# Two graph-attention layers on one core: stage seams redone around one shared memory region

**Profiler page.** How to read it: one execution, slowest core, us unless ns; L and a number is a source line. 1 busy time by engine, 2 the same in 40 slices (tenths; PEclk the granted TensorE clock), 3 DMA queues, 4 the chain that set the end, 5 groups by cost and what they waited for, 6 DMA issues and landing times. The chain is left out here.

```text
span 2102.7 us, 79640 instructions
## 1 busy us (share of the span) xinstructions
PE 1916.6 (91%) x30479; PEld 1529.6 (73%) x30479; DVE 1403.2 (67%) x3299; ACT 1117.4 (53%) x1628; POOL 721.2 (34%) x754
## 2 busy tenths in 40 slices
PE   3895999999999589899878999999999999999995
PEld 1453888888888444445447888888888888888884
DVE  4654544454445266778746788888888888888884
ACT  2662222222222143232227778877887788778873
POOL 1000000000000003999984444444444444444440
PEclk9997999999999789899988999999999999999998
DMA  5004444444443354223248899999999999999981
GB/s 185 0 0 170 155 179 165 150 159 181 159 150 116 88 166 118 86 81 102 79 153 305 291 312 323 311 298 313 324 308 303 312 323 311 297 315 325 306 300 42
DMA packets 162246, 434.27 MB, mean 207 GB/s; under 512 B 58931, under 2 KB 63028, under 8 KB 158070
## 3 DMA queue, kind: packets, MB, share of 16 engines
q0 software_dynamic: 64912, 267.42, 37.0%
q1 hardware_dynamic: 92934, 102.93, 15.3%
q10 hardware_dynamic: 4320, 62.92, 8.3%
HBM read 389.02 MB, written 44.18 MB: 206 GB/s over the span
## 5 line engine op out<-in xcount | busy, mean ns | idle before, releaser
L1785 POOL DMA_INDIRECT gt_kv<-key_value_rows,all_key_at x448 | 447.3, 998 | 517.0 <-PE gt_psO L1886 506.3
L616 PE MATMUL ga_psO<-l_emx,ga_colsT 128*128 128x260 f16 x4096 | 485.6, 274 | 0.0
L1918 ACT ACTIVATE gt_kT<-gt_psK 128x1024 f16<-128x1024 f16 x448 | 458.5, 1023 | 14.8 <-PE gt_psK L1833 13.9
L616 PEld LDWEIGHTS ga_psO<-l_emx,ga_colsT 128*128 128x128 bf16 x4096 | 391.5, 97 | 53.0
L1925 ACT ACTIVATE gt_e<-gt_psS 128x512 f32<-128x512 f32 x544 | 325.3, 598 | 186.1 <-PE gt_psS L1866 157.8
L1866 PEld LDWEIGHTS gt_psS<-gt_q,gt_kT 128*128 128x128 f16 x8704 | 329.9, 98 | 75.7 <-issue 8.5
L2019 DVE TENSOR_TENSOR gt_weight<-gt_e,gt_weight 128x512 f16<-128x512 f32 x544 | 373.9, 687 | 3.9
L1866 PE MATMUL gt_psS<-gt_q,gt_kT 128*128 128x64 f16 x8704 | 345.4, 193 | 6.3 <-issue 6.3
L639 ACT ACTIVATE ga_colsT<-ga_psT 128x768 bf16<-128x768 f32 x192 | 141.5, 739 | 383.4 <-PE ga_psT L599 321.7
L1885 PE MATMUL gt_psO<-gt_kv,gt_weight 128*128 128x65 f16 x4352 | 335.9, 193 | 2.4 <-DVE gt_weight L2019 1.7
L1886 PE MATMUL gt_psO<-gt_kv,gt_weight 128*128 128x64 f16 x4352 | 336.5, 193 | 0.0
(11 more groups left out here) (188 smaller groups left out, 2004.3 us busy)
## 6 DMA issues: line engine op xcount, KB each, us to landing
ga_rows<-in_adj ACTq DMA_DIRECT2D x30, 2048.0 KB
key_value_rows<-pj_row SPq DMA_DIRECT2D x32, 516.0 KB, 3.0
gt_q<-query_tiles SPq DMA_DIRECT2D x128, 128.0 KB
l0v_xm<-in_x SPq DMA_DIRECT2D x8, 1024.0 KB
ga_xt<-in_x SPq DMA_DIRECT2D x32, 256.0 KB
x<-ga_x SPq DMA_DIRECT2D x32, 256.0 KB
pj_h<-x SPq DMA_DIRECT2D x8, 1024.0 KB, 6.6
query_tiles<-pj_query SPq DMA_DIRECT2D x64, 128.0 KB, 2.5
```

What stands on the lines that cost most here:

```text
L616: mm = nc.tensor.matmul(psO[:, k, b, 0:sh.GC], colsT[:, k, j * P:(j + 1) * P], emx[:, j, q, b * sh.GC:(b + 1) * sh.GC], start=j == 0 and q ...
L1785: nc.gpsimd.indirect_dma_start(out=kv[:, j, :], out_offset=None, in_=rowD, in_offset=bass.IndirectOffsetOnAxis(ap=key_at[:, T, j:j + 1], a ...
L1918: nc.scalar.activation(kT[:, j % KEYS, :], psK[:, key_bank(j), :], ACT.Copy).then_inc(keys_ready, 1)
```

**Starting point.**

- median of 3 runs: 2102.88 us (2100.94 to 2105.63)
- the profiled execution: 2104.18 us, span 2102.7 us
- PE / PEld busy: 1916.6 us (91%) / 1529.6 us (73%)
- DVE / ACT / POOL busy: 1403.2 us (67%) / 1117.4 us (53%) / 721.2 us (34%)
- mean granted TensorE clock: 0.964 of full speed

**Reference program.**

```python
# layer 0
h = maximum(layernorm(x), 0)
mx = einsum('nf,hfd->hnd', h, W)
t_j = einsum('hnd,hd->hn', mx, a_dst)          # s_i cancels in the softmax
attn = softmax(where(adj > 0, s_i + t_j, -inf))
x = x + concat_heads(einsum('hij,hjd->hid', attn, mx))
# layer 1
h = maximum(layernorm(x), 0)
q, k, v = (einsum('nd,hdk->hnk', h, W) for W in (Wqs, Wks, Wvs))
scores = q @ k.T / 8 + 0.01 * eye - 1e16 * (1 - maximum(adj, eye))
x = x + einsum('hqm,hmk,hko->qo', softmax(scores), v, Wo)
```

**Change tried.** The constants have no stage: `gat_values` builds them on GpSimd beside its own loads. One region `big` of 16384 float32 words per partition holds in turn the values, the adjacency rows, and the weights and first rows of `project`. `gat_values` loads the first two adjacency tiles over values already used and casts one; `gat_attention` loads and splits the three weights and loads and normalises the first group for `project`. In `project` the transposes of the next group stand one by one behind outputs 7 to 10 rather than in a row ahead of output 0, the mean of the first keys is taken beside the first outputs, and `Wo` is split at outputs 40 and 52 rather than at the end. Both flags are raised in the last stage, and one branch stands there. The rest of the fallback is unchanged.

```diff
+def build_constants(nc, sh, c, pool, exponent, filled, ident_ready, cut):
 
     BW = sh.BW
-    with ExitStack() as ctx:
-        s = Scope(nc, ctx, "const")
-        exponent = s.sb("exponent", [P, 16], I16)
-        filled = s.sem("filled")
-        cut = s.sem("cut")
-        block = s.block()
-
-        @block.gpsimd
-        def _(pool):
-            tiles = [(c.ident, 1.0, 0.0), (c.ident_bf, 1.0, 0.0), (c.ident16, 1.0, 0.0),
-                     (c.mask_ident, mask_scale * W_SCALE, 0.0), (c.diag_mask, diag_value, MASKED)]
...
+    for n, (t, on, off) in enumerate(tiles):
+        nc.gpsimd.memset(t[:], on).then_inc(filled, 1)
+        if n == 0:
+            pool.wait_ge(filled, 1)
+            keep_where(t[:], ALU.is_equal, 0, [[-1, P]], 1, off).then_inc(ident_ready, 1)
+    nc.gpsimd.memset(c.ones_bf[:], 1.0)
...
-            load(0, 0)
+            for m in range(CT):
+                sp.dma_start(xm[:, m, :], x[m * P:(m + 1) * P, :]).then_inc(x_first[m], 16)
+            sp.dma_start(adst[:], a_dst.rearrange("(o h) d -> o (h d)", o=1).broadcast_to([P, D])).then_inc(adst_in, 16)
+            sp.sem_inc(x_in[0], 16)
+            for k in range(2):
+                sp.wait_ge(w_in[k], 16 * DC // 2)
             load(0, 1)
             if NC > 2:
                 with sp.Fori(1, NC // 2) as i:
                     for k in range(2):
                         sp.wait_ge(x_in[k], 16 * i)
                         load(i, k)
+            if emx is not None:
+                for k in range(2):
+                    sp.wait_ge(em_ready, NT_COVERED // 2 * (k + 1))
+                    sp.dma_start(pre.rows[:, k, :], adj[k * P:(k + 1) * P, :]).then_inc(adj_in[k], 16)
+                for k in range(2):
+                    sp.wait_ge(adj_in[k], 16)
 
...
-            for k in range(DC):
-                pool.dma_start(w[:, k, :].rearrange("p (h d) -> p h d", h=H),
-                               w0[:, k * P:(k + 1) * P, :].rearrange("h p d -> p h d")).then_inc(w_in, 16)
-            pool.dma_start(adst[:], a_dst.rearrange("(o h) d -> o (h d)", o=1).broadcast_to([P, D])).then_inc(adst_in, 16)
             if emx is not None:
+                build_constants(nc, sh, c, pool, exponent, filled, ident_ready, cut)
                 pool.wait_ge(tmax_ready, 1)
                 nc.gpsimd.partition_all_reduce(tmax_all[:], tmax[:], P, RMAX).then_inc(tmax_spread, 1)
 
...
+            for k in range(DC):
+                act.dma_start(w[:, k, :].rearrange("p (h d) -> p h d", h=H),
+                              w0[:, k * P:(k + 1) * P, :].rearrange("h p d -> p h d")).then_inc(w_in[k // (DC // 2)], 16)
             act.sem_inc(mx_copied, 2)
             act.wait_ge(consts_set, 2)
+            nc.scalar.activation(warm[:], eps[:], ACT.Sqrt)
 
             def std(b):
...
             std(0)
-            act.wait_ge(w_in, 16 * DC)
-            nc.scalar.activation(w16[:, 0, :, 0:D], w[:], ACT.Copy, scale=W_SCALE).then_inc(w_hi, 1)
             act.wait_ge(norm_ready, 1)
             relu_norm(0, 0)
+            for k in range(2):
+                part_of = slice(k * DC // 2, (k + 1) * DC // 2)
+                act.wait_ge(w_in[k], 16 * DC // 2)
+                nc.scalar.activation(w16[:, 0, part_of, 0:D], w[:, part_of], ACT.Copy, scale=W_SCALE).then_inc(w_hi, 1)
             relu_norm(1, 1)
             high(0, 0)
-            std(1)
             chunk_pairs(act, step)
             if emx is not None:
...
+            if emx is not None:
+                pe.wait_ge(ident_ready, 1)
             turn(0, 0)
-            pe.wait_ge(w_ready, 1)
+            pe.wait_ge(w_ready, 2)
...
+                        if first and kc == 0 and m == 0:
+                            statistics(BATCHES[1])
+                            moments(1)
+                        if first and kc == 0 and m == 1:
+                            norms(1)
...
+            def cast_row(piece):
+
+                if piece == 0:
+                    dve.wait_ge(adj_in[0], 16)
+                cols = slice(piece * P * NT // (2 * CT), (piece + 1) * P * NT // (2 * CT))
+                nc.vector.tensor_scalar(pre.rows01[:, 0, cols], pre.rows[:, 0, cols], 0.0, None, ALU.is_gt)
+
+            statistics(BATCHES[0])
+            moments(0)
+            norms(0)
+
+            def product(k):
+                part_of = slice(k * DC // 2, (k + 1) * DC // 2)
+                dve.wait_ge(w_in[k], 16 * DC // 2)
+                nc.vector.tensor_tensor(wprod[:, part_of], w[:, part_of], adst[:].unsqueeze(1).broadcast_to([P, DC // 2, D]), ALU.mult).then_inc(w_prod, 1)
+
+            dve.wait_ge(adst_in, 16)
+            product(0)
+            for k in range(2):
+                part_of = slice(k * DC // 2, (k + 1) * DC // 2)
+                dve.wait_ge(w_hi, k + 1)
+                nc.vector.scalar_tensor_tensor(w16[:, 1, part_of, 0:D], w[:, part_of], W_SCALE, w16[:, 0, part_of, 0:D], ALU.mult, ALU.subtract).then_inc(w_ready, 1)
             low(0, 0)
-            dve.wait_ge(adst_in, 16)
+            product(1)
+            dve.wait_ge(w_prod, 2)
             link = Chain(dve, w_chain)
-            link(nc.vector.tensor_tensor(wprod[:], w[:], adst[:].unsqueeze(1).broadcast_to([P, DC, D]), ALU.mult))
             link(nc.vector.tensor_reduce(wt[:], wprod[:].rearrange("p c (h d) -> p c h d", h=H), op=ALU.add, axis=AX_X))
             link(nc.vector.tensor_scalar(w16[:, 0, :, D:DH], wt[:], W_SCALE, None, ALU.mult))
             nc.vector.scalar_tensor_tensor(w16[:, 1, :, D:DH], wt[:], W_SCALE, w16[:, 0, :, D:DH], ALU.mult, ALU.subtract).then_inc(w_ready, 1)
-            first_norms(1)
             chunk_pairs(dve, step)
             if emx is not None:
                 t_less_shift(NC - 1)
...
-                sp.dma_start(rows[:, k, :], adj[k * P:(k + 1) * P, :]).then_inc(rows_in[k], 16)
-            for k in range(2):
                 sp.dma_start(xt[:, k, :], x[k * P:(k + 1) * P, :]).then_inc(x_in[k], 16)
                 sp.sem_inc(x1_out[k], 16)
 
+            def load_ahead():
+                sp.wait_ge(cast, NG * NT)
+                for k in range(2):
+                    sp.wait_ge(x1_out[k], 48)
+                sp.dma_start(pre.h0, x1D[0:GT * P, :].rearrange("(t p) d -> p t d", p=P)).then_inc(h_in, 16)
+                for n, m in ((1, wk), (0, wq), (2, wv)):
+                    for j in range(sh.DC):
+                        sp.dma_start(pre.w[:, n, j, :].rearrange("p (h d) -> p h d", h=H),
+                                     m[:, j * P:(j + 1) * P, :].rearrange("h p d -> p h d")).then_inc(w_in[n], 16)
+
             def step(i, last):
+                if last:
+                    load_ahead()
...
+            act.wait_ge(eps_set, 1)
+            act.wait_ge(stats_done, GT + 2)
+            nc.scalar.activation(pre.rstd[:, 0:GT], mv1[:, 0:GT, 1], ACT.Sqrt, bias=eps[:]).then_inc(std_done, 1)
+            act.wait_ge(turned, NG * NT)
+            for n in (1, 0, 2):
+                act.wait_ge(w_in[n], 16 * sh.DC)
+                nc.scalar.activation(pre.w16[n][:, 0], pre.w[:, n], ACT.Copy, scale=W_SCALE).then_inc(w_hi, 1)
+            act.wait_ge(norm_ready, 1)
+            act.wait_ge(h_in, 16)
+            for g in range(GT):
+                nc.scalar.activation(pre.h0[:, g, :], pre.h0[:, g, :], ACT.Relu, bias=pre.shift[:, g:g + 1], scale=pre.rstd[:, g:g + 1])
 
...
+                    if last and k == 1:
+                        split_ahead()
                     finish(t, k)
 
-            for t in range(2):
-                for g in range(NG):
-                    cast_rows(t, t, g, True)
+            def split_ahead():
+                r = pre.rstd[:, 0:GT]
+                dve.wait_ge(std_done, 1)
+                nc.vector.reciprocal(r, r).then_inc(norm_chain, 1)
+                dve.wait_ge(norm_chain, 1)
+                nc.vector.scalar_tensor_tensor(pre.shift[:, 0:GT], mv1[:, 0:GT, 0], -1.0, r, ALU.mult, ALU.mult).then_inc(norm_ready, 1)
+                for m, n in enumerate((1, 0, 2)):
+                    dve.wait_ge(w_hi, m + 1)
+                    nc.vector.scalar_tensor_tensor(pre.w16[n][:, 1], pre.w[:, n], W_SCALE, pre.w16[n][:, 0], ALU.mult, ALU.subtract)
+
+            nc.vector.memset(eps[:], EPS).then_inc(eps_set, 1)
+            dve.sem_inc(cast, NG)
             for g in range(NG):
                 read_words(0, g)
+                cast_rows(1, 1, g, True)
             in_pairs(dve, NT // 2, step)
 
             dve.wait_ge(stats_done, NT + 2)
             link = Chain(dve, chain, STEPS * NT)
             link(nc.vector.tensor_scalar(good[:, 0:NT * H], rsum[:].rearrange("p t g h -> p (t g h)"), 256.0 / E_MOST, None, ALU.is_le))
             link(nc.vector.tensor_scalar(good[:, NT * H:], mv1[:, :, 1], 1e30, None, ALU.is_lt))
-            raise_flag(nc, dve, link, good[:], bad, flag, bad_ready, bad_spread)
-
...
-            load_x(0)
-            load_weights(1, wk)
-            load_weights(0, wq)
```

(133 more changed lines are left out.)

214 lines of the change are left out of this document (82 added, 132 removed).

**Forecast.** TensorE was taken to bound the kernel nearly everywhere, with its idle time between stages cut: 19 + 12 + 23 + 2 = 56 to 57 us, from 2102.88 to 2046 us, range 2031 to 2062 in 8 of 10 cases.

**Outcome.** Change in run time: -3.0%.

The changed kernel took 2040.32 us in the median of 4 runs (2038.24 to 2042.09), the kernel before 2102.14 us beside it (2100.94 to 2105.63): a ratio of 0.9704, 95% interval 0.9692 to 0.9716, 61.8 us less. The profiled execution took 2038.59 us, span 2036.3 us; PE is busy 1906.7 us (94%), DVE 1402.9, ACT 1115.9, POOL 721.6, the mean granted clock 0.974. The work is the same as before; its pauses are shorter.

The account below looks back on a forecast made before the run.

Parts of the forecast that it names:

- The start: Kernel start: loads from about 1 us, statistics moved later, first two projections near 15 and 23 us; about 19 gained.
- Into layer 0's attention: Values to layer 0's attention: one tile cast beforehand, six transpose groups from 172, first sum at about 181; 12 us gained.
- Into the projections: Last attention tile to output 0: branch, load and splitting leave the path, output 0 at about 726; 25 us gained.
- The step that missed: Projection stage: GpSimd ends it, so an earlier output 23 is passed on; shorter waits inside the groups gain nothing.
- The term of 2 us: Projection stage: transposes now standing before output 23 take some 2 us off the gain passed on.
- Wo at the end: End of the projection stage: the 2.29 us split of Wo leaves the path, counted as 2 us gained.
- The other side that was named: Last stage: fewer pauses lower the granted clock; 6% less costs 60 us, about 2106 us; chance of slower 0.03.

**Why the prediction was right, and where it was off.**

The forecast was 2046 us with a range of 2031 to 2062, and the kernel took 2040.32 us. The direction and the main cause were right: nearly all of the 61.8 us come from TensorE's pauses between the stages, which the change shortens by loading, casting and splitting for the next stage inside the one before. In the profiled executions the last stage began 63.0 us earlier: 20.8 us at the start, 13.1 us into layer 0's attention and 27.0 us into the projections make 60.9 of them. Two steps about the projection stage were wrong: shorter waits inside its groups did gain something, and the split of Wo at its end was not on the path. That the 2 us forecast for that split came out as 2.4 is luck. Putting single parts back shows the causes: with the constants in a stage of their own again the kernel took 2052.52 us and gained 13.3 us less; with the first adjacency tiles loaded behind the barrier 2053.90 us, 15.1 less; with the weights loaded and split behind the barrier 2057.81 us, 18.6 less; with the transposes in a row ahead of each group 2049.46 us, 10.3 less.

**The start, forecast 19 us, measured 20.8.** It was said that loads would leave near 1 us, not 13.68, and that the two first projections would start near 15 and 23 us. They left at 0.91 and the projections started at 16.33 and 21.56. The loads alone are 12.8 us of it. From the first load to the first projection it takes 15.4 us rather than 19.4, which gives 4.0 us; the second tile's projection starts 5.2 us behind the first rather than 9.9, as it no longer waits for a reduction and a batch of statistics on VectorE, which gives 4.7 us; and 0.7 us are lost again by the last projection of the values. Of these only the loads were tried alone. The first transposes were released by GpSimd's identity tile at 12.22; that cost the first projection some 0.5 us (it came 15.4 us after the loads left, and 14.9 us with the constants built in a stage beforehand). ScalarE's table load, 1.28 us in this trace, stood behind the first statistics at 22.23 us before, where ScalarE waited for the weights until 27.66 anyway; now it comes at 6.38 us, ahead of the first square root at 10.16. The Trainium skill, "ScalarE: Activation LUTs", section "What ACT_TABLE_LOAD costs", gives about 1283 ns for it; by that, the trace agrees.

**Into layer 0's attention, forecast 12 us, measured 13.1.** The claim was that one tile loaded and cast beforehand leaves about six groups of transposes at 1.3 us each. They took 8.1 us (151.32 to 159.39), 1.35 us each. With the rows loaded behind the barrier again, TensorE waited 16.84 us rather than 8.81, and the first sum came 12.8 us later in the seam.

**Into the projections, forecast 25 us, measured 27.0.** The claim was that the weights would be ready under the last attention tile and that branch, loads and splits leave the path. All three weights were split at 672.8 us, before the last sum ended at 674.7. The 27.0 us can be divided by the runs: loads and splits 16.5 us, the row of transposes ahead of output 0 4.5 us, and of the 6.0 us left the branch with its flag is 4.8 us. The branch is read from the two traces, it was not tried alone. The other 1.2 us are not isolated; from the first transfer to the split of the third weight it took 25.8 us in the kernel before and 24.5 us in the changed one with weights and rows loaded behind the barrier, which is about as much. The timeline of the kernel before at this seam, from the reduction of the check to the first transfer of the projection stage, and further down the last wait ahead of output 0:

```profile
712.71 0.45 DVE L167 TENSOR_REDUCE ga_bad<-ga_good 128x1 f32<-128x288 f32 x1
...
713.87 0.14 DVE L170 CAST all_flag<-ga_bad 1x1 int32<-1x1 f32 x1 [0.52 <-POOL ga_bad L176]
...
718.95 0.41 SPq L1305 DMA_DIRECT2D pj_h<-x  x1
...
747.13 1.97 PE L1372 MATMUL pj_psT<-all_ident,pj_h 128*128 128x128 f32 x8 [1.23 <-DVE pj_w L1518]
```

From the end of that reduction (713.16) to the first transfer it was 5.8 us with flag and branch. In the changed kernel the reduction ends at 678.67 and the transfer leaves at 679.70, 1.0 us: 4.8 us less. The flag itself is 0.85 us of that. The Trainium skill, "Advanced Engine Details and Errata", section "Control Flow Timing", puts a compare-and-branch at about 108 ns. No run here shows the instruction alone; the seam with flag, load and branch costs far more than that. The mean of the first keys, which the change also takes off this path, was not what output 0 waited for: the transposes ahead of output 0 were released at 747.1 by VectorE's split of the third weight, and the last copy of the mean had ended at 746.5.

**The step that missed: what reaches the end of the projection stage.** It was said that GpSimd's 264 operations end the stage, so that an earlier output 23 is passed on less 2 us for transposes now ahead of it, and that shorter waits inside the groups gain nothing. The first half holds in the changed kernel, where TensorE had all else done and waited 5.48 us for GpSimd's last tile. In the kernel before it was a near tie: TensorE waited 0.3 us for GpSimd, and the next stage began behind the last output, as shown below. The term of 2 us was mis-sized: from output 0 to the slots it took 71.4 us before and 70.5 after, a gain of 0.9, while GpSimd's own work grew from 261.3 to 263.1 us. And "gain nothing" was wrong by some 5 us. With the transposes in a row the stretch from output 0 to the gathered stage took 340.9 us, with them apart 336.0, though the slots came no earlier behind output 0. Most of it doesn't show in the total. In the kernel before the same stretch took 337.5 us, 3.4 less than with the transposes in a row and the rest of the change in place, so other parts of the change cost 3.4 us there; which ones is open (the split of Wo and the mean of the first keys now stand in this stretch). The two nearly cancel, and it is luck that a forecast of no gain inside the stage came within 1.5 us. TensorE and GpSimd ran almost even: before, TensorE waited 21.2 us for transposes and 0.3 us for GpSimd; after, not for transposes but 23.5 us for GpSimd. Most of what the order inside the groups saved in waits turned into that new wait. The two are so even that giving two of GpSimd's eight tiles to VectorE, which takes 4.6 us for one, brought no gain that the runs show (2038.20 us, interval of the ratio 0.9683 to 0.9715), as the next stage then starts behind the last output instead.

**Wo at the end, forecast 2 us, measured 2.4, but for another reason.** It was said that the 2.29 us split of Wo leaves the path. It wasn't on it. The end of the stage in the kernel before (the last output's split, the last naming of keys, the next stage), and with the transposes in a row and Wo split earlier:

```profile
1083.73 0.69 DVE L1652 SCALAR_TENSOR_TENSOR pj_row<-pj_psP,pj_row 128x512 f16<-128x512 f32 x1 [1.75 <-ACT pj_row L1489]
...
1084.23 0.19 PE L1393 MATMUL pj_psI<-pj_w,pj_hot 128*128 128x14 f16 x1 [0.26 <-POOL pj_hot L1358]
...
1089.00 0.73 DVE L1978 TENSOR_SCALAR gt_own<-all_slot_one,all_own_at 128x64 f16<-128x64 f16 x4 [1.18 <-PEq L104]
```

```profile
1031.64 0.69 DVE L1705 SCALAR_TENSOR_TENSOR pj_row<-pj_psP,pj_row 128x512 f16<-128x512 f32 x1 [1.75 <-ACT pj_row L1545]
...
1036.23 0.73 DVE L2032 TENSOR_SCALAR gt_own<-all_slot_one,all_own_at 128x64 f16<-128x64 f16 x4 [3.18 <-PEq L105]
```

(`pj_row` holds the rows of an output, `all_own_at` part of what the naming gives.) Behind the last output's split SyncE sends its rows out and waits until they have landed, 2.8 us in the kernel before, to about 1087.8; Wo's split ended just then (1087.82). The next stage began 4.58 us behind the output's split (1084.42 to 1089.00). Without a split of Wo at the end it still began 3.90 us behind it (1032.33 to 1036.23), and 4.19 us with two of GpSimd's tiles given to VectorE. So the split cost 0.7 us at most, an estimate from these differences. The 2.4 us come about since the last naming is now late: the last output's split ended 5.0 us ahead of it (1018.61 to 1023.63), its rows are out, and only the naming is waited for. What the split of Wo costs where it is now wasn't isolated.

**The other side that was named** was a lower granted clock in the last stage once the pauses are gone. It didn't come. The gathered stage in windows (duration, busy us and instructions of each engine, granted clock, DMA share, GB/s), with the two seams ahead of it, before and after:

```profile
core 0: us, PE busy (x) PEld busy (x) DVE busy (x) ACT busy (x) POOL busy (x), PEclk, DMA share, GB/s
163.30:193.30 30.00, 4.83 (x39) 3.99 (x40) 13.97 (x46) 7.92 (x13) 0.00 (x0) 0.58 0.59 235
709.20:751.50 42.30, 12.32 (x46) 7.87 (x47) 16.69 (x32) 18.00 (x22) 2.50 (x3) 0.60 0.57 145
1089.00:2102.70 1013.70, 958.24 (x22048) 835.12 (x22048) 795.16 (x1766) 781.91 (x1121) 447.67 (x449) 0.98 0.87 296
```

```profile
core 0: us, PE busy (x) PEld busy (x) DVE busy (x) ACT busy (x) POOL busy (x), PEclk, DMA share, GB/s
142.50:159.40 16.90, 4.89 (x40) 3.89 (x40) 11.28 (x42) 7.95 (x13) 0.00 (x0) 0.61 0.41 156
674.70:690.00 15.30, 8.13 (x29) 4.54 (x29) 8.19 (x25) 5.52 (x9) 2.12 (x2) 0.67 0.37 110
1026.00:2036.30 1010.30, 956.79 (x22048) 833.98 (x22048) 794.73 (x1767) 781.35 (x1121) 448.75 (x449) 0.98 0.87 297
```

The granted clock of the gathered stage is 0.98 in both. In the seams it stands at 0.58 to 0.67 in both kernels, a mean over stretches at 2.4 GHz (1.0 in these rows) and, behind TensorE's pauses, at 1.2 GHz: into the projections of the changed kernel it was 0.50 from 680 to 688 us and 1.00 from 690 to 692. The seams are just shorter. At the start of the gathered stage the kernel is 63.0 us ahead, against 56 forecast. The 7 us between are 1.8 at the start, 1.1 and 2.0 at the next two seams, 0.6 in layer 0's attention, 1.1 from the 2 us for transposes, net of GpSimd's longer work, and 0.4 at the end of the stage. The other 3.4 us between the profiled executions lie in the gathered stage, whose main work the change leaves as it was, and the medians show them only in part, if at all.

**What to carry to other kernels.**

Read each seam as a chain from the last result of one stage to the first of the next, and price what of it can be done under the stage before; here three such chains gave 61 of the 63 us by which the last stage began earlier, with the engines' work nearly unchanged. Before counting a gain inside a stage, look for the engine that ends it and how far behind the next one is: 24 us of waits taken from TensorE became 23.5 us of waits for GpSimd, and the stage got 5 us shorter. And before counting a step that stands ahead of a barrier, look for all that ends beside it: Wo's split ended together with the transfer of the last rows, and taking it away alone would have given 0.7 us at most. Such loads can go over data of the running stage that is already used: the adjacency rows went over half of the values while the other half was in use, and that stage ended at most 0.3 us later for it.

**What the runs showed that was not expected.**

GpSimd's first operation that isn't a memset came late in both kernels. Before, an iota started at 9.18 us after 7.18 us of idle time for which the trace shows no wait; in the changed kernel an affine select, put ahead of everything else, started only at 11.56 us after 10.44 us idle. TensorE's first transposes wait for its result (12.22 us), at a price of about 0.5 us here, but loads still faster than these would not bring them forward. The cause of the delay was not isolated.
